# A fused two-layer transformer kernel: partition halves swapped by DMA in the first feed-forward, its output by one transposing product a tile, and the norm of layer 1 on two engines with keys first

**Trace summary.** How to read it: one execution, slowest core, us unless ns; L and a number is a source line. 1 busy time by engine, 2 the same in 40 slices (tenths; PEclk the granted TensorE clock), 3 DMA queues, 4 the chain that set the end, 5 groups by cost and what they waited for, 6 DMA issues and landing times.

```text
span 374.2 us, 5736 instructions
## 1 busy us (share of the span) xinstructions
PE 349.5 (93%) x2039; PEld 248.5 (66%) x2039; DVE 289.2 (77%) x633; ACT 233.8 (62%) x327; POOL 64.6 (17%) x108
## 2 busy tenths in 40 slices
PE   0899999999998999996969999999999999999996
PEld 0576868778783423683537777777777778885655
DVE  3759787677754499674798999899989998639763
ACT  1354434334317587656596888888888888656461
POOL 3470010010001000046023000413242214001000
PEclk9999999999999999999997999999999999999999
DMA  5500000000000000000000000000000000000101
GB/s 171 161 3 2 0 3 1 2 0 2 0 2 0 1 0 2 1 0 2 0 0 2 1 2 0 0 0 0 0 0 0 0 0 2 0 2 1 30 28 57
DMA packets 10101, 4.44 MB, mean 12 GB/s; under 512 B 4056, under 2 KB 9952, under 8 KB 10080
## 3 DMA queue, kind: packets, MB, share of 16 engines
q1 hardware_dynamic: 9360, 4.10, 3.9%
q10 hardware_dynamic: 720, 0.07, 0.2%
HBM read 3.12 MB, written 1.05 MB: 11 GB/s over the span
## 4 chain that ended last, share of the span: by engine, by line
PE 80%; DVE 10%; ACT 7%; DMA 1%; issue 1%; POOL 0%; DVEq 0%
PE b L1529 15%; PE sc L1511 13%; PE b L1316 8%; PE turn L1520 7%; PE sc L1291 7%; PE sc L1570 3%; PE turn L1587 2%; PE b L1587 2%; DVE nrm L811 2%; PE turn L1303 2%; PE sc L1357 2%; PE b L1303 2%; PE turn L1381 2%; PE turn L1264 1%; PE b L1570 1%; DVE ybuf L1000 1%
## 5 line engine op out<-in xcount | busy, mean ns | idle before, releaser
L1529 PE MATMUL b<-v,pT 128*128 128x128 f32 x512 | 64.2, 280 | 0.0
L1529 PEld LDWEIGHTS b<-v,pT 128*128 128x128 f32 x512 | 61.4, 196 | 0.6 <-issue 0.5
L1064 DVE TENSOR_SCALAR band<-scores 128x2048 uint8<-128x2048 f32 (+1 forms) x51 | 56.8, 1170 | 2.7 <-ACT scores L660 2.7
L1511 PE MATMUL sc<-ybuf,qbuf 128*128 128x512 f32 x120 | 54.4, 596 | 0.0
L660 ACT ACTIVATE scores<-sc 128x1024 f32<-128x1024 f32 x32 | 32.7, 1024 | 20.0 <-PE sc L1511 17.0
L1520 PEld LDWEIGHTS turn<-ident,probs 128*128 128x128 f32 x256 | 30.1, 144 | 11.9 <-issue 7.4
L1520 PE MATMUL turn<-ident,probs 128*128 128x128 f32 x256 | 34.3, 278 | 3.3 <-ACT pT L714 1.6
L1316 PE MATMUL b<-v,pT 128*128 128x128 f32 x272 | 36.3, 280 | 1.0 <-DVE pT L907 0.9
L1511 PEld LDWEIGHTS sc<-ybuf,qbuf 128*128 128x128 f32 x120 | 22.1, 193 | 22.8 <-issue 22.8
L714 ACT ACTIVATE pT<-turn 128x1024 f32<-128x1024 f32 x32 | 32.7, 1022 | 6.1 <-PE turn L1520 6.1
L1116 DVE CUSTOM_DVE_ANT_0 probs<-mult,scores 128x2048 f32<-128x2048 uint8 x16 | 36.4, 2274 | 0.0
(11 more groups left out here) (271 smaller groups left out, 607.4 us busy)
## 6 DMA issues: line engine op xcount, KB each, us to landing
xres<-in_L_attn_x SPq DMA_DIRECT2D x4, 256.0 KB, 7.9
out<-xres SPq DMA_DIRECT2D x4, 256.0 KB, 2.3
wmod<-in_L_wmod SPq DMA_DIRECT2D x2, 192.0 KB, 5.5
wmod<-in_L_wmod SPq DMA_DIRECT2D x1, 384.0 KB, 7.9
wfc_raw<-in_L_ffn_w_fc SPq DMA_DIRECT2D x4, 64.0 KB
wpr_raw<-in_L_ffn_w_proj SPq DMA_DIRECT2D x1, 256.0 KB
wqkv<-in_L_attn_W_qkv SPq DMA_DIRECT2D x1, 192.0 KB, 4.3
wqkv_raw<-in_L_attn_Wq SPq DMA_DIRECT2D x1, 64.0 KB, 3.3
```

The lines of the kernel that those rows point to most:

```text
L1064: last = nc.vector.tensor_scalar(steps8[:, k, a:b], scores[:, u, a:b], BAND_EDGES[k] / SCALE1, float(BAND_FLIPS[k]), ALU.is_ge, ALU.mult)
L1511: last = mm(bank[c], qbuf[:, u, :], kT[:, c * C:(c + 1) * C], start=True, stop=True)
L1529: last = mm(bank[6 + u][:, 0:P], pT[:, k // TPC, k % TPC, :], v[:, k, :], start=(k == 0), stop=(k == T - 1))
```

**Timings so far.**

| what | before |
|---|---|
| time, median of 3 runs | 374.47 us (373.1 to 375.89) |
| the profiled execution's own time | 376.04 us |
| its span | 374.2 us |
| TensorE matmul busy | 349.5 us (93%) |
| VectorE busy | 289.2 us (77%) |
| ScalarE busy | 233.8 us (62%) |
| GpSimd busy | 64.6 us (17%) |
| first gelu of the second and of the third cycle (group r = 1) start | 132.80 and 145.13 us |
| TensorE busy from 204 to 306 us | 102.0 of 102 us |
| granted clock from 190 to 204 us, as a share of full speed | 0.76 |

**Computes.**

```python
def ffn0(x, ...):                      # layer 0
    gf = global_net(x.mean(axis=1))    # one scalar for the sequence
    out = x
    for _ in range(3):
        tf = coupling_net(out)         # 128 -> 128 -> 64 -> 32 -> 1, gelu, gelu, gelu, sigmoid
        coupling = 0.1 + adaptive_range * (0.7 * gf + 0.3 * tf - 0.5) * 2.0
        o_r, o_i, p_r, p_i = split(out, 4, axis=-1)
        out = out + coupling * concatenate([p_r, -p_i, -o_r, o_i], axis=-1)
    return out

x = x + gb * ffn0(layernorm(x) * (1 + cb) + sb)

def attn1(x, W_qkv, b_qkv, W_proj, b_proj):    # layer 1
    q, k, v = split(x @ W_qkv + b_qkv, 3)
    s = (q @ k.T) * 8 ** -0.5                  # 2048 x 2048, one head
    xn = sigmoid(s)
    s = s * where(xn > .95, 2.0, where(xn > .85, 1.5, where(xn < .1, .1, where(xn < .25, .3, 1.0))))
    return softmax(s) @ v @ W_proj + b_proj

x = x + ga * attn1(layernorm(x) * (1 + ca) + sa)
x = x + gb * ffn1(layernorm(x) * (1 + cb) + sb)   # 8 experts, one chosen for each token
```

**Modification.** The signed permutation product is gone. The sync queue copies the upper 64 partitions of each chunk's state to the lower 64 of a second buffer and the reverse, once for each of the three cycles, and the sign is a factor for each partition. Coupling, product and addition become two operations of VectorE, `(th + a) * swapped` and `step * that + state`, for both groups; the couplings on ScalarE and the updates of the twisted state are gone. In the last cycle the state is scaled by gb on VectorE, the last step is added to it there, and TensorE turns the finished sum by one product a tile beside that of the residual. Each cycle has two filler products fewer.

Of the norms of layer 1, those of chunks 0 and 1 are applied by ScalarE out of PSUM with a shift from GpSimd, those of chunks 2 and 3 by VectorE out of PSUM. The residual is copied out of PSUM by VectorE, behind the norms, with the bias row added in the same operation; GpSimd added it before. Keys and queries come first in the list of products, values last. The first score tile is taken through bands and maximum by halves of the keys, and its exponential is moved before the last fetches.

```diff
 
-        KV_JOBS = (("k", 0, 2), ("v", 0, 3), ("q", 0, 0), ("k", 1, 1), ("v", 1, 2), ("k", 2, 3), ("k", 3, 4),
-                   ("v", 2, 5), ("v", 3, 4), ("q", 1, 7), ("q", 2, 6), ("q", 3, 7))
-        HALF = 2 * C
-        HALVES = S // HALF
-        TWIST_BANK = (6, 5, 7, 1)
+        KV_JOBS = (("q", 0, 1), ("k", 0, 0), ("k", 1, 1), ("k", 2, 6), ("k", 3, 7), ("q", 1, 6), ("q", 2, 7),
+                   ("q", 3, 6), ("v", 0, 5), ("v", 1, 4), ("v", 2, 7), ("v", 3, 6))
         CONTEXT_BANK = 7
...
+            def swap_halves(cyc, n):
+                a, b = slice(0, P // 2), slice(P // 2, P)
+                t = slice(n * C, (n + 1) * C)
+                sp.dma_start(vT[a, t], ybuf[b, cyc, t]).then_inc(swap_ready[n], 16)
+                sp.dma_start(vT[b, t], ybuf[a, cyc, t]).then_inc(swap_ready[n], 16)
+
+            for n in range(G):
+                sp.wait_ge(side_ready, QKV_JOBS + n + 1)
+                swap_halves(0, n)
+            for cyc in range(1, CYCLES):
+                for r in (1, 0):
+                    for u in range(2):
+                        sp.wait_ge(y_ready[r], cyc * 2 + (u + 1))
+                        swap_halves(cyc, chunk_of(r, u))
             for g in range(G):
...
+                if g < 2:
+                    s, d = slice(2 * T + g * TPC, 2 * T + (g + 1) * TPC), slice(g * TPC, (g + 1) * TPC)
+                    pool.wait_ge(stats_ready, 2 * G + g + 1)
+                    pool.tensor_scalar(minus_mean[:, d], mv[:, s, 0], -1.0, None, ALU.mult)
                 ln_rstd(2, g)
+                if g < 2:
+                    pool.wait_ge(rstd_ready, 2 * G + g + 1)
+                    pool.tensor_tensor(shift1[:, d], minus_mean[:, d], rstd[:, s], ALU.mult).then_inc(shift1_ready, 1)
 
             def place_query(j, u):
...
                 gelu3(0, cyc)
-                couple_z0(cyc)
-
-            act.wait_ge(scalars_ready, 1)
+                tanh_z(0, cyc)
+
             for cyc in range(CYCLES - 1):
                 cycle_act(cyc)
...
 
-            def save_residual(g):
-                act.wait_ge(stats_ready, 2 * G + g + 1)
-                nc.scalar.activation(xres[:, g * TPC:(g + 1) * TPC, :],
-                                     bank[FFN_OUT_BANK[g]].rearrange("p (t e) -> p t e", t=TPC),
-                                     ACT.Copy).then_inc(res_saved, 1)
+            def residual_norm(g):
+                act.wait_ge(shift1_ready, g + 1)
+                for t in range(TPC):
+                    k = g * TPC + t
+                    last = nc.scalar.activation(nrm[:, g, t, :], bank[FFN_OUT_BANK[g]][:, t * P:(t + 1) * P], ACT.Identity,
+                                                bias=shift1[:, k:k + 1], scale=rstd[:, 2 * T + k:2 * T + k + 1])
+                last.then_inc(norm_ready, 1)
...
-            save_residual(0)
-            save_residual(1)
+            residual_norm(0)
+            residual_norm(1)
             first_norm_affine(0)
-            save_residual(2)
-            for n in range(3):
-                fetch_kv(n)
+            fetch_kv(0)
             first_norm_affine(1)
-            save_residual(3)
+            fetch_kv(1)
+            fetch_kv(2)
+            first_norm_affine(2)
+            fetch_scores(0, 0, 0)
+            first_norm_affine(3)
             fetch_kv(3)
             fetch_kv(4)
-            first_norm_affine(2)
-            first_norm_affine(3)
-
-            fetch_scores(0, 0, 0)
+            fetch_scores(0, 0, 1)
             fetch_kv(5)
             fetch_kv(6)
-            fetch_scores(0, 0, 1)
...
             for h in range(HALVES):
                 fetch_scores(1, 1, h)
+            fetch_kv(7)
+            exponentiate(0, 0)
+            fetch_kv(8)
+            fetch_kv(9)
             act.wait_ge(s1_ready, 2 * HALVES)
             top_sign(1).then_inc(signs_ready, 1)
-            fetch_kv(len(KV_JOBS) - 1)
-            exponentiate(0, 0)
+            fetch_kv(10)
+            fetch_kv(11)
             attend_act(0, 0, exp=False)
             attend_act(1, 1)
             with act.Fori(1, T // 2 - 2) as pair:
...
-            nc.vector.tensor_scalar(cpl_a[:, :], cpl_a1[:, :], 0.1, None, ALU.add).then_inc(scalars_ready, 1)
+            nc.vector.tensor_scalar(cpl_a[:, :], cpl_a1[:, :], 0.1, step_inv[:, :], ALU.add, ALU.mult)\
+              .then_inc(scalars_ready, 1)
             dve.wait_ge(scalars_ready, 1)
             base = links[0]
-            dve.wait_ge(tw_ready, G)
-
-
-
-            def coupling(r, u, cyc):
+
+            def coupled(r, u, cyc):
+                n = chunk_of(r, u)
                 dve.wait_ge(th_ready[r], cyc * 2 + (u + 1))
-                nc.vector.tensor_scalar(cpl[:, r, u, :], th[:, r, u, :], cpl_b[:, :], cpl_a[:, :],
-                                        ALU.mult, ALU.add).then_inc(dve_chain, 1)
+                dve.wait_ge(swap_ready[n], 32 * (cyc + 1))
+                return nc.vector.scalar_tensor_tensor(out=gain[:, r, u, :], in0=th[:, r, u, :], scalar=cpl_a[:, :],
+                                                      in1=vT[:, n * C:(n + 1) * C], op0=ALU.add, op1=ALU.mult)
 
             def state(i, k):
                 return ybuf[:, i, k * C:(k + 1) * C]
 
-            def couple(r, cyc, at):
+            def couple(r, u, cyc):
+                k = chunk_of(r, u)
+                link(coupled(r, u, cyc))
+                nc.vector.scalar_tensor_tensor(out=state(cyc + 1, k), in0=gain[:, r, u, :], scalar=step_signed[:, :],
+                                               in1=state(cyc, k), op0=ALU.mult, op1=ALU.add).then_inc(y_ready[r], 1)
...
-                lose(1, cyc, cyc * 9 + (base + 7))
-                lose(0, cyc, cyc * 9 + (base + 9))
-            links[0] = base + 9 * (CYCLES - 1)
+                for r in (1, 0):
+                    for u in range(2):
+                        couple(r, u, cyc)
+            scale_state(1)
+            scale_state(0)
 
 
             def last_gain(g):
                 r, u = 1 - g // 2, g % 2
-                if r == 1:
-                    coupling(r, u, CYCLES - 1)
-                    links[0] += 1
-                    dve.wait_ge(dve_chain, links[0])
-                else:
-                    dve.wait_ge(cpl_ready, 2 * (CYCLES - 1) + u + 1)
-                nc.vector.tensor_tensor(gain[:, r, u, :], cpl[:, r, u, :],
-                                        vT[:, g * C:(g + 1) * C], ALU.mult).then_inc(gain_ready, 1)
+                link(coupled(r, u, CYCLES - 1))
+                dve.wait_ge(scaled_ready, g + 1)
+                nc.vector.scalar_tensor_tensor(out=state(0, g), in0=gain[:, r, u, :], scalar=last_step[:, :],
+                                               in1=state(0, g), op0=ALU.mult, op1=ALU.add).then_inc(gain_ready, 1)
 
 
             def residual_stats(g):
@@ -1041,18 +1030,34 @@
                 ln_stats(2 * G + g, g, bank[FFN_OUT_BANK[g]].rearrange("p (t e) -> p t e", t=TPC))
 
             def residual_norm(g):
-                dve.wait_ge(res_saved, g + 1)
-                ln_norm(2 * G + g, g)
+                dve.wait_ge(rstd_ready, 2 * G + g + 1)
+                for t in range(TPC):
+                    k = (2 * G + g) * TPC + t
+                    last = nc.vector.tensor_scalar(nrm[:, g, t, :], bank[FFN_OUT_BANK[g]][:, t * P:(t + 1) * P],
+                                                   mv[:, k, 0:1], rstd[:, k:k + 1], ALU.subtract, ALU.mult)
+                last.then_inc(late_norm_ready, 1)
+
+            def save_residual(g):
+                if g < 2:
+                    dve.wait_ge(norm_ready, 2 * G + g + 1)
+                nc.vector.tensor_tensor(xres[:, g * TPC:(g + 1) * TPC, :],
+                                        bank[FFN_OUT_BANK[g]].rearrange("p (t e) -> p t e", t=TPC),
+                                        add1_row[:, :].unsqueeze(1).to_broadcast([P, TPC, P]),
+                                        ALU.add).then_inc(res_saved, 1)
 
             last_gain(0)
             last_gain(1)
             residual_stats(0)
-            for g in range(1, G):
-                if g + 1 < G:
-                    last_gain(g + 1)
-                residual_stats(g)
-                residual_norm(g - 1)
-            residual_norm(G - 1)
+            residual_stats(1)
+            last_gain(2)
+            last_gain(3)
+            residual_stats(2)
+            residual_stats(3)
+            dve.wait_ge(wvp_ready, 1)
+            residual_norm(2)
+            residual_norm(3)
+            for g in (2, 3, 0, 1):
+                save_residual(g)
 
             BLINKS = 4
 
...
 
-            base = links[0]
-            bands(0, 0, base)
+            def first_bands(h):
+                s, w = slice(h * HALF, (h + 1) * HALF), slice(h * HALF // 4, (h + 1) * HALF // 4)
+                dve.wait_ge(s1_ready, h + 1)
+                top_step(0, h * HALF, (h + 1) * HALF)
+                link(lower_steps(0, h * HALF, (h + 1) * HALF))
```

(138 more changed lines are left out.)

87 lines of the change are left out of this document (23 added, 64 removed).

**Outcome.** Slower: a run takes 0.84% more time than it did.

| what | before | changed |
|---|---|---|
| median time | 375.18 us (6 runs, 373.09 to 376.39) | 379.39 us (6 runs, 375.75 to 379.77) |
| ratio to before | | 1.0084, 95% interval 1.0046 to 1.0121 |
| the profiled execution's own time, and its span | 376.04 us, 374.2 us | 377.75 us, 375.6 us |
| mean granted clock of the profiled execution | 0.991 | 0.985 |
| TensorE / VectorE / ScalarE / GpSimd busy | 349.5 / 289.2 / 233.8 / 64.6 us | 342.0 / 286.2 / 227.2 / 63.8 us |

Every engine has less to do, and the kernel is slower by 0.8%.

The account below looks back on a forecast made before the run. Short chains between engines were taken to bound the kernel where the change acts, TensorE alone only from about 206 us. Gains 1 + 1.8 + 6.2 = 9 us take 374.5 to 365.5; with 0.5 for the clock, 366.0 us, range 360.5 to 371.0.

Parts of the forecast that it names:

- the stages before the feed-forward stay as they were: Everything ahead of the feed-forward, layer 0's attention included: no term in the sum, so counted as 0.
- Entry: Entry of the feed-forward: four twist products and their copies leave, small context products come forward; about 1 us gained.
- Cycles: Two repeated feed-forward cycles: ScalarE's two couplings of 0.81 us go, ScalarE waits for a state instead; about 0.9 us each, 1.8 in all.
- The swaps by DMA: Feed-forward cycles, strongest way to slower: at 7.9 us each, one after another, a cycle lasts 31.6 us, the kernel about 404.
- Norms and first tile: Layer 1's start: second half of first scores about 8 us earlier, first bands' end about 9, first turned tile 6.2.
- what the prediction took off between maximum and turn: Layer 1's first tile: ScalarE's value fetches and a 2 us sign before the first turn cut 9 us to 6.2.
- the gain of the first tile reaches the pipeline behind it: Layer 1: bringing its first turned tile forward should reach the kernel's end almost whole.
- The clock: Slice from 196 to 206 us, where the clock dips once: fewer products may lengthen the dip; 0.5 us allowed.

Follow-up runs that it names:

- a second kernel: The kernel before, with only GpSimd's constants reordered as in the change (twist clearing and selects behind the bias additions, small sign columns in their place): 381.38 us, ratio 1.0154.

**Why the prediction was wrong.**

Forecast were 366.0 us, 9 us less than before; measured were 379.39 us against 375.18, so 4.2 us more.

The main cause of the slowdown lies at the start of the program, in lines that the change didn't edit. GpSimd makes constants there and then adds a bias row to four chunks, while VectorE makes the last of its first norms. The change shortened the constants by about 0.4 us. In its profiled execution the additions then met the last norm, which took 4.43 us instead of 0.34; TensorE waited 3.9 us and ran at 1.2 GHz afterwards. With the shorter constants alone put into the kernel before, it took 381.4 us against 375.9, with a norm of 4.50 us (its additions began 0.7 us earlier than before). With the additions held back behind the norms, the changed kernel took 374.8 us instead of 379.4, or 0.9984 instead of 1.0084 of the kernel before.

By stages, the changed kernel's profile against one of the kernel before that kept its full clock (it had GpSimd's additions behind the norms, which moved nothing else: 374.7 us against 375.9, ratio 0.9974, interval 0.9946 to 1.0002):

| stage | forecast | measured |
|---|---|---|
| up to the end of layer 0's attention | 0 (not considered) | +7.1 (116.27 against 109.21 us) |
| entry of the feed-forward, to the first coupling | -1 | +0.5 (19.02 against 18.50) |
| two repeated cycles | -1.8 | -1.4 (23.10 against 24.54) |
| from there into the steady rhythm of layer 1 | -6.2 | -1.9 (53.02 against 54.87) |
| sum | -9 | +4.3 (spans 375.6 against 371.3) |

- **The step that failed first: that the stages before the feed-forward stay as they were.** The sum began at the feed-forward and put everything ahead of it at nothing, without a reason. The full diff did take work out of GpSimd's constants and put a chain of small operations, each waiting for the one before it, into VectorE's, both in layer 0's attention. The 7.1 us divide as follows. Holding the additions back won 3.6 us of stage (116.27 to 112.66). Moving the constants behind them as well won 2.3 more, down to 110.34: beside GpSimd's constants a norm had still taken 1.02 us, and the clock had still fallen (0.60 from 24 to 28 us; with the constants moved it was 1.00). That fall is not in every execution: with the additions held back and the fillers in place four of six runs had a mean clock of 0.999 or 1.000. The 1.1 us left are VectorE's chain at the fourth tile, 4.03 us from tile to tile instead of 2.93.
- **Entry: wrong in sign.** Taking out the four twist products was counted as a gain of about 1 us. They also filled a gap. Without them TensorE was busy for 1.85 of 4 us (122 to 126 us) and then had a clock of 0.60 for 4 us. With the additions held back, four products that nothing reads were put back in their place: the clock stayed full there, the first coupling came 1.8 us earlier (130.91 against 132.70 us), and the kernel took 371.7 us instead of 374.8.
- **Cycles: right.** 0.7 us a cycle was won where 0.9 was forecast: ScalarE's two couplings of 0.81 us left the path, and the wait for a state replaced a part of them. The swaps by DMA, feared as the strongest way to a slower kernel (7.9 us each, one after another), landed in 2.2 us a half and ended no wait in the cycles.
- **Norms and first tile: right in direction, three times too large.** The term that was mis-sized is the first one, by how much sooner the scores come. The second half of the first scores was put 8 us earlier and came 2.8 us earlier, counted from the third cycle's first coupling (25.22 us behind it against 28.05); so the first maximum came 4.5 us earlier and not 9, and the first turned tile 1.8 and not 6.2. What the prediction took off between maximum and turn was right: 2.8 us forecast, 2.7 measured, with ScalarE's value fetches and sign taking 4.1 us behind the first exponential (193.2 to 197.3), where the turn had followed within 0.2 us. A part of the missing 5.2 us is known. ScalarE's norm of chunk 1 needs a shift from GpSimd that came 4.1 us after its statistics, and chunk 0's keys queued behind that norm; with chunk 0's keys moved ahead of it the first turned tile came 1.64 us earlier. Where the other 3.6 us were overrated stays open. That the gain of the first tile reaches the pipeline behind it was right: from the first turned tile to the score product of the steady rhythm it took 14.1 us in the changed kernel (197.29 to 211.41) and 14.2 before (192.91 to 207.12).
- **The clock was allowed 0.5 us.** It decides more than that here. The kernel before takes 373.1 us at a mean clock of 1.00 and 376.1 at 0.991; by two traces that are alike from 24 to 195 us, one with 2.4 GHz near 197 us and one with 1.2, that stretch is worth 2.9 us. The start that came 1.64 us earlier in the experiment with the keys ahead was lost in the same way: the clock behind it was 0.72 instead of 1.00, and the kernel was no faster (372.7 against 371.7 us).

GpSimd's part in the late shift, from the timeline of the changed kernel:

```profile
163.61 0.23 POOL L444 TENSOR_SCALAR veps<-mv 128x4 f32<-128x4 f32 x1
163.92 1.04 POOL L446 TENSOR_TENSOR rstd<-veps,neghalf 128x4 f32<-128x4 f32 x1
...
166.58 0.59 POOL L444 TENSOR_SCALAR veps<-mv 128x4 f32<-128x4 f32 x1
167.26 1.51 POOL L446 TENSOR_TENSOR rstd<-veps,neghalf 128x4 f32<-128x4 f32 x1
```

The same two operations take 1.27 us for chunk 0 and 2.10 us for chunk 1, where VectorE makes the last gains beside them out of two inputs in SBUF. That the gains slow them was not tested.

So the rest of the change isn't bad: with its additions out of the way and the fillers kept it took 371.7 us, 1% less than before (ratio 0.9899, interval 0.9852 to 0.9946).

The single times say how the 4.2 us divide between waiting and clock; this is a reading of runs as they fell, not an experiment. At the same mean clock the changed kernel is no slower than the one before: one run took 375.75 us at 0.991, where the kernel before took 375.8 to 376.5, and one took 377.75 at 0.985, where the kernel before took 377.5 and 378.1 at 0.986. With the additions held back it took 1.7 to 3.4 us less at about the same clock (374.1 us at 0.990; 374.7 to 375.3 at 0.985 and 0.986; 376.4 to 376.9 at 0.982, against 379.4 to 379.8 at 0.981). Read so, the long wait took back about what the feed-forward and the norms had won, and the excess over the kernel before goes with time at half clock. In the profiled execution that time lies beside and behind the long norm (from 20 to 32 us the clock was 0.92, 0.50 and 0.72 by stretches of 4 us) and from 122 to 130 us, where the fillers were missing. One thing stays open. Four of the six runs of the changed kernel had a mean clock of 0.981 and the profiled one 0.985, so they had more half clock than the profile shows, and where it lay was not recorded.

**What to carry to other kernels.**

Read a diff for every engine's queue, not only for the stage it is about: a queue that becomes shorter moves what stands behind it, and may push it into an operation of the neighbour. Where GpSimd and VectorE work on SBUF side by side, let a semaphore set the order of the long operation and the short critical one, instead of leaving it to lengths that happen to fit. Before counting a TensorE product as saved, look at how busy the stretch is without it, and keep a filler where the clock falls in its absence. Compare single runs at the same mean clock before a difference of medians is laid to a wait.

**What the runs showed of the hardware.**

- A VectorE norm of 128x128 in float32, from SBUF to SBUF, was held for longer than one operation of GpSimd: it started at 20.65 us beside a select, and was let go at 25.08, after three additions of 1.25 us that had begun later than it. It was free when GpSimd itself stood still, waiting for this very norm. The same came in a second kernel, from 19.93 to 24.43 us. The Trainium skill, SBUF — State Buffer, sections "SBUF: two separate sides" and "Who interferes with whom", says that the two engines share a pair of ports under an exclusive lock, which on VectorE's side an operation like this norm takes in a two-port mode, and that the one that comes second blocks for the whole instruction of the other. The trace agrees that the wait is a full stop (4.43 us for work of 0.34), and shows besides that it can last over a run of operations standing close together. It need not: in the kernel before, the last four norms at the entry of layer 1 stood beside three such additions and took 0.70, 1.31, 1.30 and 0.33 us. The changed kernel's norms that read PSUM followed each other every 0.33 us and took 0.40 to 0.41 us each in the record, with GpSimd at work beside the first four; this fits the second section, by which an operation with at most one input in SBUF and outside the two-port modes does not contend with GpSimd.
- The granted clock near 197 us was 0.50 in one execution and 1.00 in another of kernels whose instructions start within 0.03 us of each other from 24 to 195 us. The order and the times of the work ahead of it, as these traces show them, did not settle whether it fell.
- A swap of halves inside SBUF, 128 KB from 64 partitions to the other 64, lands in 2.2 us; eight of them in a cycle of 11.55 us ended no wait that the trace shows.
